# A two-layer transformer block on one core: the order of work in the cross attention's softmax and pairs of heads, where the latent attention adds its mask, and where the router's logits are copied

## What was changed

Four pieces.

1. **Router.** The copy of the logits (`logits_dve`) moves ahead of the second chunk's `h_lo`, in both mixtures.
2. **Cross attention, first two heads.** The maxima of heads 0 and 1 are taken with `rk` before the query factor is multiplied in. The factor (now with 1/sqrt(D) in it, by `times=HD`) multiplies the four maxima of each head, and ScalarE's exponentials take it as their scale. `rk` gets the factor afterwards, so that heads 2 to 15 need no scaling (L1867 is gone, `scale=1.0`). `key_scores(1)` goes ahead of `query_means`, the last `query_store` behind `weights(0)`, and 10 dummy matmuls stand where 14 stood.
3. **Cross attention, pairs from n = 0.** `values_x` of both heads come first, then `mix_ctx(n + 1, 0)`; ScalarE and VectorE are reordered to match, and `turn_x(2n + 5)` moves into the next step between the two `values_x`.
4. **Latent attention.** Steps 2 to 6 add the mask on VectorE instead of TensorE. In the last step ScalarE splits `wb` of step 6 ahead of the exponentials instead of behind them.

```diff
+        def logits_dve(dve, k):
+            nc.vector.memset(lg[:, :, 8:16], SENT)
+            dve.wait_ge(ff["lg"], 3 * k + 3)
+            nc.vector.tensor_copy(lg[:, :, 0:8], ps[:, 7, 0:8 * NT]...).then_inc(ff["dve"], 1)
...
             nc.vector.tensor_tensor(hh[:, u, :], sg[:, u, :], ps[:, 2 * u + 1, :], ALU.mult).then_inc(ff["h"], 1)
+            if routed is not None:
+                logits_dve(dve, routed)
             dve.wait_ge(ff["hhi"], m + 1)
...
                 some(values_x, 2 * n, 0)
+                if n >= PAIRED:
+                    if n > PAIRED:
+                        some(turn_x, 2 * n + 3, 1)
+                    some(values_x, 2 * n + 1, 1)
                 if within(2 * n + 2):
                     mix_ctx(pe, n + 1, 0)
-                some(key_scores, 2 * n + 5, 1)
-                some(values_x, 2 * n + 1, 1)
+                if n > -2:
+                    some(key_scores, 2 * n + 5, 1)
+                if n < PAIRED:
+                    some(values_x, 2 * n + 1, 1)
                 some(out_x, 2 * n, 0)
                 if n == -2:
-                    busy(pe, 4, 14)
+                    busy(pe, 4, 10)
...
                 if n == -3:
+                    key_scores(pe, 1, 1)
                     query_means()
                 some(out_x, 2 * n + 1, 1)
-                some(turn_x, 2 * n + 5, 1)
+                if n < PAIRED:
+                    some(turn_x, 2 * n + 5, 1)
...
-... ACT.Exp, bias=mx[:, k:k + 1], scale=HD ** -0.5, accum_out=sm[:, k:k + 1])
+... ACT.Exp, bias=mx[:, k:k + 1], scale=rms[:, NKT + g:NKT + g + 1] if m < 2 else 1.0, accum_out=sm[:, k:k + 1])
...
+            largest(0, 0)
+            variance(slice(NKT, NKT + NT), ps[:, 2, NKT:NKT + NT], 4, HD)
+            dve.wait_ge(l1["var"], 4)
+            scaled(0, 0)
+            largest(1, 1)
+            scaled(1, 1)
+            weights(0, 0)
+            query_store(dve, H - 1)
+            nc.vector.tensor_tensor(rk, rk, rms[...]...).then_inc(l1["placed"], 1)
...
+        MASK_PE = (0, 1, STEPS - 1)
...
-            nc.tensor.matmul(ps[:, 3, :], ident_bf[:], mask_bf[:]..., start=True, stop=False, ...)
+            if j in MASK_PE:
+                nc.tensor.matmul(ps[:, 3, :], ident_bf[:], mask_bf[:]..., start=True, stop=False, ...)
...
                 if j == STEPS - 1:
                     outs(j - 1, (j - 1) % 2)
+                    hi_part(act, "b", 0, NA + j - 1, L1A)
                 act.wait_ge(la["sh"], j + 1)
...
-                if j:
+                if 1 <= j < STEPS - 1:
                     hi_part(act, "b", 0, NA + j - 1, L1A)
...
+                if j not in MASK_PE:
+                    nc.vector.tensor_tensor(groups(st), groups(ps[:, 3, :]), mask[:]..., ALU.add).then_inc(la["dve"], 1)
+                    dve.wait_ge(la["dve"], c.up())
+                nc.vector.tensor_reduce(mx[:], groups(masked_of(j)), AX.X, ALU.max, negate=True).then_inc(la["dve"], 1)
```

More of the change, by code:

```diff
@@ L1555, in build @@
         QBANKS = (3, 0, 1)
+        PAIRED = 0
         def query_square(m):
@@ L1771, in exps @@
                     k = 4 * u + g
-                    last = nc.scalar.activation(pr[:, u, g * S:(g + 1) * S], pr[:, u, g * S:(g + 1) * S], ACT.Exp, bias=mx[:, k:k + 1], scale=HD ** -0.5, accum_out=sm[:, k:k + 1])
+                    last = nc.scalar.activation(pr[:, u, g * S:(g + 1) * S], pr[:, u, g * S:(g + 1) * S], ACT.Exp, bias=mx[:, k:k + 1], scale=rms[:, NKT + g:NKT + g + 1] if m < 2 else 1.0, accum_out=sm[:, k:k + 1])
                 last.then_inc(l1["e"], 1)
@@ L1801, in pair_step @@
                 split_a(hi_part, act, 2 * n + 2)
+                if n >= PAIRED:
+                    some(outs, 2 * n + 1, 1)
                 if within(2 * n + 2):
                     mixed(n + 1, 0)
-                some(outs, 2 * n + 1, 1)
-                some(exps, 2 * n + 5, 1)
+                if n < PAIRED:
+                    some(outs, 2 * n + 1, 1)
+                    some(exps, 2 * n + 5, 1)
                 some(turned, 2 * n + 4, 0)
+                if n >= PAIRED:
+                    if within(2 * n + 2):
+                        mixed(n + 1, 1)
+                    some(exps, 2 * n + 5, 1)
                 split_a(hi_part, act, 2 * n + 3)
                 split_b(hi_part, act, 2 * n + 2)
-                if within(2 * n + 2):
-                    mixed(n + 1, 1)
-                some(turned, 2 * n + 5, 1)
+                if n < PAIRED:
+                    if within(2 * n + 2):
+                        mixed(n + 1, 1)
+                    some(turned, 2 * n + 5, 1)
                 split_b(hi_part, act, 2 * n + 3)
@@ L1828, in l1x_dve, with variance @@
             dve.wait_ge(l1["set"], 1)
-            def variance(cols, mean, n):
+            def variance(cols, mean, n, times=1):
                 dve.wait_ge(l1["ms"], n)
-                nc.vector.tensor_scalar(rms[:, cols], mean, 1.0 / (H * HD), 1e-6, ALU.mult, ALU.add).then_inc(l1["var"], 1)
+                nc.vector.tensor_scalar(rms[:, cols], mean, times / (H * HD), times * 1e-6, ALU.mult, ALU.add).then_inc(l1["var"], 1)
             for m in range(H):
-                if m == H - 1:
-                    query_acc(dve, m)
-                query_store(dve, m)
-                if not by_pool(m) and m < H - 1:
+                if m < H - 1:
+                    query_store(dve, m)
+                if not by_pool(m):
                     query_acc(dve, m)
@@ L1888, in pair_step @@
             def pair_step(n):
-                some(weights, 2 * n + 4, 0)
+                if n > -2:
+                    some(weights, 2 * n + 4, 0)
                 some(outs, 2 * n, 0)
+                if n >= PAIRED:
+                    some(outs, 2 * n + 1, 1)
+                    if within(2 * n + 2):
+                        mixed(n + 1, 0)
                 if n > -2:
-                    some(scores, 2 * n + 5, 1)
-                if within(2 * n + 2):
-                    mixed(n + 1, 0)
-                some(weights, 2 * n + 5, 1)
-                some(outs, 2 * n + 1, 1)
+                    some(largest, 2 * n + 5, 1)
+                if n < PAIRED:
+                    if within(2 * n + 2):
+                        mixed(n + 1, 0)
+                    some(weights, 2 * n + 5, 1)
+                    some(outs, 2 * n + 1, 1)
                 if within(2 * n + 2):
                     mixed(n + 1, 1)
-                some(scores, 2 * n + 6, 0)
-                if n == -3:
-                    scores(1, 1)
-            for n in range(-3, H // 2):
+                if n >= PAIRED:
+                    some(weights, 2 * n + 5, 1)
+                some(largest, 2 * n + 6, 0)
+            largest(0, 0)
[6 more added lines that the diff above has]
+            query_store(dve, H - 1)
+            nc.vector.tensor_tensor(rk, rk, rms[:, NKT:NKT + NT].unsqueeze(2).broadcast_to([P, NT, S]), ALU.mult).then_inc(l1["placed"], 1)
+            dve.wait_ge(l1["placed"], 2)
+            for n in range(-2, H // 2):
                 pair_step(n)
@@ L1954, in l1a_scores @@
                 pe.wait_ge(la["e"], j)
-            nc.tensor.matmul(ps[:, 3, :], ident_bf[:], mask_bf[:].unsqueeze(1).broadcast_to([P, B, T]), start=True, stop=False, skip_group_check=True)
+            if j in MASK_PE:
+                nc.tensor.matmul(ps[:, 3, :], ident_bf[:], mask_bf[:].unsqueeze(1).broadcast_to([P, B, T]), start=True, stop=False, skip_group_check=True)
             apart(pe)
@@ L1961, in l1a_scores @@
                         r = rows_of(a)
-                        last = nc.tensor.matmul(ps[r, 3, cols], qrot[r, e, cols], krot[r, e, cols], start=False, stop=e == 1, skip_group_check=True)
+                        last = nc.tensor.matmul(ps[r, 3, cols], qrot[r, e, cols], krot[r, e, cols], start=e == 0 and j not in MASK_PE, stop=e == 1, skip_group_check=True)
             last.then_inc(la["s"], 1)
@@ L2104, in l1a_act, with masked_of, count_of @@
             outs(STEPS - 1, 1)
-        STEPSA = 2
+        def masked_of(j):
+            return st if j not in MASK_PE else ps[:, 3, :]
+        def count_of(j):
+            return 2 * j + sum(k not in MASK_PE for k in range(j))
         def l1a_dve(dve):
```

42 lines of the change are left out of this document (21 added, 21 removed).

## The computation

```
# L0 and L1 mixture of experts: the router
router_logits = x @ w_gate
probs = softmax(router_logits);  topk_w, topk_ids = top_k(probs, 2)

# L1 cross attention: H = 16 heads of D = 128, keys from the context (128 per sequence)
q = rms_norm(x @ q_w + q_b, nq_s)            # the mean square is over all 16 heads: one factor per token
k = rms_norm(context @ ki_w + ki_b, nki_s)
out = softmax((q @ k.T) / sqrt(D)) @ (context @ vi_w + vi_b)
x = x + out @ o_w + o_b

# L1 latent attention: 16 heads of 128, one latent (kv) for all of them
att = (rope(x @ W_d + b_d) @ rope(kv).T) / sqrt(128)
att = where(causal, att, -inf);  y = softmax(att) @ kv;  x = x + y @ W_proj + b_proj
```

## The kernel as it stood

| | us |
|---|---|
| median of 3 runs | 872.93 (870.93 to 876.23) |
| the profiled execution: its own time | 877.42 |
| its span, first to last instruction | 875.6 |
| TensorE matmuls busy | 809.4 (92%) |
| VectorE, ScalarE, GpSimd busy | 587.3, 452.9, 359.9 |

### One profiled run, no edit

The page is one execution under the profiler, slowest core; times in us unless marked ns, Lnnn a source line. Parts: engine busy times, 40 slices in busy tenths (PEclk is TensorE's granted clock), DMA queues, the critical chain, the costliest instruction groups (busy, mean ns, idle before and its releaser), DMA issues.

```text
span 875.6 us, 16465 instructions
## 1 busy us (share of the span) xinstructions
PE 809.4 (92%) x6020; PEld 636.2 (73%) x6020; DVE 587.3 (67%) x890; ACT 452.9 (52%) x979; POOL 359.9 (41%) x401
## 2 busy tenths in 40 slices
PE   8889998899999799999979999888997999999997
PEld 7523335688888588687658888767885788888886
DVE  5989985787878577797756665566774455455453
ACT  2878885344544345354545666424553445444543
POOL 2288886332422344355801112213332445444442
PEclk9855555999999999998989999998999999999999
DMA  5189996022111122111201111101110233332331
GB/s 176 42 152 161 177 174 127 25 61 79 56 54 57 49 73 90 38 47 55 61 1 37 38 43 43 61 25 49 50 38 25 73 91 96 88 104 83 101 91 49
DMA packets 107066, 64.35 MB, mean 73 GB/s; under 512 B 71921, under 2 KB 94961, under 8 KB 106994
## 3 DMA queue, kind: packets, MB, share of 16 engines
q1 hardware_dynamic: 106994, 63.37, 29.0%
HBM read 46.05 MB, written 0.52 MB: 53 GB/s over the span
## 4 chain that ended last, share of the span: by engine, by line
PE 60%; DVE 16%; POOL 9%; issue 6%; ACT 5%; DMA 2%; SPq 1%; DVEq 0%; POOLq 0%; ACTq 0%
PE ps L159 16%; PE ps L160 14%; PE ps L161 14%; POOL pt L780 6%; PE ps L1636 3%; DVE x L1404 2%; PE ps L1962 2%; PE ps L1112 2%; PE ps L1616 2%; POOL nb L787 1%; DVE qrot L2129 1%; DVE u_lo L1878 1%; PE ps L1123 1%; DVE qodd L2112 1%; ACT h_hi L1388 1%
## 5 line engine op out<-in xcount | busy, mean ns | idle before, releaser
L294 POOL TENSOR_TENSOR wa_lo<-raw,wa_hi 128x512 fp32r<-128x512 f32 (+1 forms) x120 | 143.6, 1200 | 190.8 <-ACT wa_hi L283 190.4
L294 POOL TENSOR_TENSOR wb_lo<-raw,wb_hi 128x256 fp32r<-128x256 f32 (+1 forms) x112 | 95.7, 855 | 236.8 <-ACT wb_hi L283 236.8
L159 PE MATMUL ps<-xt_hi,wa_hi 128*128 128x512 f32 (+1 forms) x348 | 139.2, 400 | 3.9 <-DVE lg L1333 3.0
L160 PE MATMUL ps<-xt_lo,wa_hi 128*128 128x512 f32 (+1 forms) x348 | 135.1, 388 | 0.0
L161 PE MATMUL ps<-xt_hi,wa_lo 128*128 128x512 f32 (+1 forms) x348 | 134.6, 387 | 0.0
L1398 DVE TENSOR_TENSOR h_lo<-hh,h_hi 128x512 fp32r<-128x512 f32 x56 | 61.8, 1103 | 48.3 <-ACT h_hi L1388 48.3
L283 ACT ACTIVATE wa_hi<-raw 128x512 fp32r<-128x512 f32 (+1 forms) x120 | 64.7, 549 | 53.8 <-PE ps L161 30.0
L883 ACT ACTIVATE kres<-ps,nb,qs 128x1024 int16<-128x1024 f32 x64 | 77.0, 1204 | 17.9 <-POOL nb L787 15.8
L1016 DVE TENSOR_REDUCE nm<-ps 128x1 f32<-128x1024 f32 x64 | 78.0, 1222 | 9.9 <-PE ps L706 7.6
L1396 DVE TENSOR_TENSOR hh<-sg,ps 128x512 f32<-128x512 f32 x56 | 38.5, 687 | 65.2 <-PE ps L161 61.0
L159 PEld LDWEIGHTS ps<-xt_hi,wa_hi 128*128 128x128 f32 x348 | 66.8, 192 | 16.8 <-issue 5.0
(11 more groups left out here) (307 smaller groups left out, 1860.1 us busy)
## 6 DMA issues: line engine op xcount, KB each, us to landing
raw<-w_l1f SPq DMA_DIRECT2D x44, 256.0 KB, 2.7
raw<-w_l1f SPq DMA_DIRECT2D x44, 128.0 KB, 2.0
raw<-w_l0a SPq DMA_DIRECT2D x16, 256.0 KB, 2.7
raw<-w_l1p SPq DMA_DIRECT2D x32, 128.0 KB, 2.1
raw<-w_l1x SPq DMA_DIRECT2D x32, 128.0 KB, 2.2
raw<-w_l1a SPq DMA_DIRECT2D x16, 256.0 KB, 2.5
raw<-w_l0f SPq DMA_DIRECT2D x12, 256.0 KB, 2.7
raw<-w_l0a SPq DMA_DIRECT2D x16, 128.0 KB, 2.1
```

The costliest lines, as they stand in the source:

```text
L159: nc.tensor.matmul(o, a[0], b[0], start=start, stop=False, **kw)
L160: nc.tensor.matmul(o, a[0], b[1], start=False, stop=False, **kw)
L294: last = nc.gpsimd.tensor_tensor(split_lo, src, split_hi.bitcast(F32), ALU.subtract)
```

## Measured

The kernel now needs 1.0% less time.

| | before | changed |
|---|---|---|
| median of the runs on one chip, 7 each | 870.87 (869.77 to 876.23) | 862.12 (859.93 to 867.7) |
| ratio, 95% interval | | 0.9896 [0.9867, 0.9925] |
| the profiled execution: its own time | 877.42 | 862.9 |
| its span | 875.6 | 861.1 |
| busy: TensorE, VectorE, ScalarE, GpSimd | as above | 796.4, 586.7, 454.5, 362.0 |

The kernel is faster, by 1.0%, some 9 us. Forecast were 13.95 us and 859.0. The two profiled executions differ by 14.5 us, which looks like the forecast but isn't: the one of before was long for its kernel (877.42, where its medians were 871 to 873).

What follows compares the result with a forecast made beforehand. Both loops were taken to run close to TensorE, leaving its waits and own instructions to win; 0.85 + 0.15 + 2.1 + 4.75 + 2.45 + 3.65 = 13.95 us off 877.42 gave 863.5, less 4.5 for the median 859.0, range 853 to 866.

Steps and rivals of the forecast that it cites:

- The router's copy: Mixtures: copy no longer queued behind `h_lo`, so TensorE waits less; -0.85 us in the first, -0.15 in the second.
- the next condition of the same matmul counts: GpSimd's low part of `wa`: First mixture: TensorE's matmul then waits for this split and starts at 304.70 instead of 305.56, -0.85 us.
- The first two heads: Cross attention's start: earlier exponentials, a dropped scaling, less a pointer cost of 0.3; together -2.1 us (1.9 to 2.4).
- The exponentials start 2.18 us earlier: First two heads: only one multiplication of four numbers stands behind GpSimd's power, so exponentials start at 442.02 instead of 444.20.
- 10 dummies have room: First two heads: TensorE's own work, head 1's scores first and 10 dummies, doesn't catch up with the 2.18 us gain.
- the rival of more half clock: TensorE falls to half clock in two more stretches, each costing up to 1.6 us: 862.1; 10 in 100.
- The pairs: Cross attention: TensorE's wait per pair goes, period 13.51 to 12.65 us; sum -4.75 us.
- the rival in which VectorE holds the pairs: Second `weights` of a pair runs beside GpSimd's splits, 1.43 instead of 0.69; ring 13.05, total 861.0; 20 in 100.
- The mask: Latent attention: moving it to VectorE cuts a step from 10.04 to 9.6 us; sum -2.45 us (1.5 to 3).
- the exponentials start 0.7 later and still end before VectorE wants them: Latent steps: VectorE's 0.7 us addition lies in its wait for the projection; steps take 9.6, -0.45 in each of three.
- The last latent step: Splitting `wb` ahead of the exponentials removes TensorE's 2.65 us wait for GpSimd; -3.65 us, or -2.4 at the present clock.
- The base: Profiled execution 877.42, median of runs 872.93, 4.5 below; 863.5 less this gives 859.0.

Runs made afterwards that it cites:

- third set of experiments: Experiments 8, 10, 11 and 12 on another chip, before 871.13 (20 runs); the changed kernel repeated there without edit took 863.48, ratio to before 0.9908.
- experiment 8: Changed kernel with the router's copy put back behind the second chunk's low part: 863.61, against 863.48 for the changed kernel in the same set.
- experiment 6: Changed kernel with 16 dummy matmuls instead of 10 while TensorE waits for the first weights: 860.15, ratio to before 0.9880.
- experiment 7: Changed kernel with the last pair's weight splits ahead of ScalarE's other work: 861.85, ratio to before 0.9898.
- experiment 9: Changed kernel with VectorE's masked scores written back to PSUM, where the exponentials read them: 861.88, ratio to before 0.9896.
- experiment 3: Changed kernel with the weight split of the last latent step behind the exponentials again: 866.18, ratio to before 0.9897.
- experiments 6 and 10: The second is the changed kernel with 16 dummies, last pair's splits early and masked scores in PSUM: 858.4, ratio to before 0.9852.

## Looking back

### Why the prediction came out as it did

The direction was right, and the time lies in the range. That the gain is beyond 1% isn't settled: the ratio is 0.9896, its interval reaches to 0.9925, and the third set of experiments has 0.9908. The size was too large: 13.95 us forecast, some 9.3 by the stages, 8.8 and 7.7 in the medians. The time missed by less, 3.1 us (862.12 against 859.0), and part of that is luck: the base was the median of 3 runs (872.93), and that of 7 is 870.87, 2.1 lower.

- **The router's copy, -1.0 forecast, 0 shown.** The failed step is "the next condition of the same matmul counts: GpSimd's low part of `wa`". That split belongs to a later block; nothing held the matmul, and all 2.94 us of the wait went. But the wait wasn't a loss to begin with: VectorE's routing behind it has the same length, and TensorE only came earlier to the next wait, for the same chain. I priced the wait that ended, not the chain that it sat in. The second mixture's 0.15 isn't there either. Any gain through the clock is open (experiment 8).
- **The first two heads, -2.1 forecast, -0.4 measured.** "The exponentials start 2.18 us earlier" was right: 3.43 - 1.26 = 2.17. The pointer cost a little more than I took: 0.48 instead of 0.39 us for each exponential, some 0.37 for four instead of 0.3. By the Trainium skill (ScalarE: Activation LUTs, What ACT_TABLE_LOAD costs) each pointer operand adds about 93 ns, an estimate of 0.37 for four; the trace agrees (the exponentials start 0.479 us apart with the pointer, 0.387 before). The failed step is "10 dummies have room": they left 2.41 us of wait, and the half clock behind it cost 1.3 us (experiment 6). That was the rival of more half clock, at one place. It named the fewer dummies as the cause; that more of them mend it is shown, that 14 would have is not.
- **The pairs, -4.75 forecast, -5.3 measured.** Period 12.60 to 12.61 against 12.65 forecast, no wait for `u_lo`, `weights` at 692 ns: the rival in which VectorE holds the pairs didn't occur. One small term was wrong: the last mix was to have no wait and still waits 1.03 us for `u_lo`. What the sum lacks is the other end of the moved work, ScalarE's splits behind the last `u_hi`: +0.8 to +1.0 (experiment 7). I had followed `u_hi` to TensorE and not the splits behind it to the transfers.
- **The mask, -2.45 forecast, -0.7 to -1.0 measured.** The addition does take 0.69 us and lies in a wait of VectorE. The failed step is "the exponentials start 0.7 later and still end before VectorE wants them": they end 0.21 us late, since they now read SBUF. With the sum in PSUM the step is 9.60 and the stage -2.2 to -2.4 (experiment 9), which is about the forecast. By the Trainium skill (Perfetto Trace Analysis, Optimizing Scalar/DVE Operations) a ScalarE operation pays about 93 ns of access on SBUF and 51 on PSUM, 42 ns apart; the trace agrees with 0.333 - 0.290 = 0.043 us. "`weights` is hit less" was right, but most of the delay beside GpSimd only moved on: the median of `weights` fell from 1431 ns to 692, that of the product behind it (`rotated`, 1762 ns in before) rose to 2040, in the groups of operations by minimum, median and maximum:

```profile
L2199 DVE TENSOR_TENSOR soft<-soft,rc x8: 691/692/1455, 573.9 to 646.4; 128x512 f32<-128x512 f32 x8
```

```profile
L2175 DVE TENSOR_TENSOR qrot<-qrot,qodd x8: 1224/2040/2324, 565.7 to 636.2; 128x1024 f32<-128x1024 f32 x8
```

- **The last latent step, -3.65 forecast, -3.6 to -3.8 measured**: 2.6 for the wait, the rest for the clock, which doesn't fall behind that wait in every execution (experiment 3). From the first exponential to the copy of the transposes the forecast had 4.41 us, and the trace has 648.05 - 643.62 = 4.43.
- **The base.** I took 4.5 us off the profiled time to come to the median. That was right, and without it the forecast would have been 863.5, near the measured value by two errors that cancel.

### What to carry to other kernels

A wait is worth what the chain behind it shortens: before pricing a copy that comes earlier, follow the engine that released it to its own next wait. When work is moved to clear a path, follow all that stood behind it on its engine too, down to the buffer that it frees and the transfer that waits for the buffer. Where a chain of small operations is rearranged, see that TensorE stays busy up to its new end. Leave an intermediate result in the memory in which its reader was fastest.

### What the runs showed of the hardware

- The same kernel has different stretches of half clock in different executions: from the last keys to the power, where experiments 6 and 10 have the same instructions, it takes 34.2 us with nothing at half, or 38.3 with 10.0 at half; in the two profiles of before, 35.7 (3.6) and 38.4 (11.5). Its reach (some 4 us with the same instructions) is larger than four of the five pieces of this change.
- After a wait of 2.41 to 2.43 us TensorE's clock was at half in all eight traces with 10 dummies ahead of the wait, after one of 1.12 us behind 16 dummies in neither of two; after one of 2.36 us behind 14 dummies it stayed full in the one trace that has this.
- Eight ScalarE exponentials of 64 columns with their sums follow each other at 0.333 us out of SBUF and 0.290 out of PSUM; a pointer as scale adds 0.09 us to one of 128 columns (0.39 to 0.48).
- VectorE's product of two SBUF tiles of 1024 columns takes 1.22 us alone and up to 2.32 beside GpSimd's splits (`rotated`); GpSimd's split of 512 columns takes 1.51 us there against 1.30 in the last step, where no such product stands beside it. Taking one VectorE operation out of GpSimd's way put the next one in it: on the chain of waits the two took 1.43 + 1.70 us before and 0.69 + 2.25 after, so of the 0.74 us most was lost again.
